# A per-pixel Gaussian blur: both image halves blurred in alternation on the two column strips of TensorE, weight sums by a product with ones

### Which function is being tuned?

```python
# per image: x is 64 channels x 256 x 256, float32
h   = relu(einsum('chw,co->ohw', x, w1) + b1)                # 32 hidden values per pixel
ks  = relu(einsum('ohw,o->hw', h, w2) + b2) * 20.0 + 1.0     # one width per pixel
wgt = exp(-gauss / (2 * (ks / 3) ** 2))                      # 81 taps per pixel, gauss = u*u + v*v
wgt = wgt / sum(wgt over the 81 taps)
low = sum over 81 taps of shifted(x) * wgt[tap]              # the same weights for all channels
enhanced = x + low
x = (enhanced - mean(enhanced)) / sqrt(var(enhanced) + 1e-5) # per channel
# then layer 1: 3x3 filters made from x, applied to x, leaky relu, a dense 3x3 conv, + x
```

### Which lines change?

- `blur` now works on a whole pair: at each of its 9 steps it issues the product for the upper half (output partitions 0-63) and then that for the lower half (64-127). Before, all 9 steps of one half came ahead of those of the other.
- The path for weight sums is gone (`tap_argument`, `tap_weights`, `tap_sum`, the old `weight_sums`, `sum_reciprocal`, `spread_r`, `keep_r`). In its place TensorE multiplies the weights, in band-matrix form, by a 128x64 matrix of ones: four float32 products with 512 columns per pair, the halves again in alternation. ScalarE makes the inverse as exp(-ln(sum)).
- Widths: ScalarE takes over the clamp, the square and the conversions to bf16, GpSimd the subtractions, VectorE keeps the reciprocal.
- The buffers for weights are 3 pairs in place of 4 units. GpSimd takes 3 of 8 arguments, as before.
- Transfers: all of `x` (bands 4 to 15, 1 MB each) is now issued ahead of the first `xt` load of the loop. Before, `x` of band n+4 was issued just ahead of the four `xt` loads of band n+2. The weights of layer 1's dense convolution are loaded at the end of the stage; their place serves as a buffer until then.

```diff
@@ sync
+            for n in range(4, NBAND):
+                load_x(n)
             for n in range(NBAND - 1):
-                if n + 4 < NBAND:
-                    load_x(n + 4)
                 for q in range(NQ):
-                    sp.wait_ge(bands_done, UB * n + 2 * q + 2)
+                    sp.wait_ge(low_ready, NQ * n + q + 1)
                     load_xt(n + 2, q)
+            sp.wait_ge(ksum_done, NM)
+            sp.dma_start(l1c[:, WCONV_AT:], l1_const[:, WCONV_AT:]).then_inc(wconv_in, 16)
@@ tensor
-                moving = band[:, g % NBAND_BUF].rearrange("p g k o -> p (g k o)")
-                for j in range(*blocks):
+                for j in range(NJ):
+                    if j == NJ - 1 and q + 1 < NQ:
+                        pe.wait_ge(*xt_loaded(n, q + 1))
                     lo, hi = max(0, 128 * j - 64), min(128 * NG, 128 * j + 64)
                     out_lo, out_hi = max(0, 64 * (j - 1)), min(64 * NG, 64 * (j + 1))
-                    mm = pe.matmul(low_ps[m % 2][C * s:C * s + C, out_lo:out_hi], xt_sb[:, NG * q + j, s, :],
-                                   moving[:, lo:hi], start=(j == 0), stop=(j == NJ - 1), skip_group_check=True)
+                    for s in range(2):
+                        moving = band[:, m % PAIR_BUF, s].rearrange("p g k o -> p (g k o)")
+                        mm = pe.matmul(low_ps[m % 2][C * s:C * s + C, out_lo:out_hi], xt_sb[:, NG * q + j, s, :],
+                                       moving[:, lo:hi], start=(j == 0), stop=(j == NJ - 1), skip_group_check=True)
+                mm.then_inc(low_ready, 1)
+
+            def weight_sums(m):
+
+                if m:
+                    pe.wait_ge(ln_done, m)
+                else:
+                    pe.wait_ge(hmax_done, 10)
+                for k in range(2):
+                    for s in range(2):
+                        mm = pe.matmul(sum_ps[C * s:C * s + C, :], ones_64[:, :], band[:, m % PAIR_BUF, s, :, k, :],
+                                       start=(k == 0), stop=(k == 1), skip_group_check=True)
+                mm.then_inc(sum_ready, 1)
+
+            def pair_step(m):
+
+                blur(m)
+                weight_sums(m)
+                if m % NQ == 0 and m // NQ + 1 < NBAND:
+                    turn_parts(m // NQ + 1)
+                if m + 3 < NM:
+                    for s in range(2):
+                        spread_a(2 * (m + 3) + s)
+                if m + FIRST_PAIRS < NM:
+                    hidden(m + FIRST_PAIRS)
@@ scalar
+            def sum_inverse(m):
+
+                act.wait_ge(sum_ready, m + 1)
                 if m >= 2:
                     act.wait_ge(blur_done, m - 1)
+                act.activation(r_sb[:, m % 2], sum_ps[:, :], ACT.Ln).then_inc(ln_done, 1)
+                act.wait_ge(ln_done, m + 1)
+                act.activation(r_sb[:, m % 2], r_sb[:, m % 2], ACT.Exp, scale=-1.0).then_inc(r_done, 1)
+
+            def pair_step(m):
+
+                after = m // NQ + 2
+                if m % NQ == 3 and after < NBAND:
+                    split_hi(after)
+                if m + 2 < NM and on_pool(2 * m + 5):
+                    keep_a(2 * m + 5)
+                if m:
+                    sum_inverse(m - 1)
+                if m + 1 < NM:
+                    weights(2 * m + 3)
+                if m % NQ == 2 and after < NBAND:
+                    widths(after)
+                if m + 2 < NM:
+                    weights(2 * m + 4)
+                if m % NQ == 3 and after < NBAND:
+                    split_mid(after)
@@ vector
+            def pair_step(m):
+
+                if m % NQ == 1 and m // NQ + 1 < NBAND:
+                    keep_parts(m // NQ + 1)
+                if m + 2 < NM:
+                    argument(2 * m + 4)
+                if m:
+                    normalised_blur(m - 1)
+                if m + 2 < NM and not on_pool(2 * m + 5):
+                    argument(2 * m + 5)
+                if m + 11 < NM:
+                    hidden_max(m + 11)
+                if m + 10 < NM:
+                    hidden_sum(m + 10)
+                if m >= 2:
+                    statistics(m - 2)
...
@@ gpsimd
+            def pair_step(m):
+
+                if m % NQ == 0 and m // NQ + 1 < NBAND:
+                    width_last(m // NQ + 1)
+                if m + 2 < NM and on_pool(2 * m + 5):
+                    argument(2 * m + 5)
+                if m:
+                    enhance(m - 1)
+                if m + 11 < NM:
+                    hidden_weigh(m + 11)
+                if m % NQ == 3 and m // NQ + 2 < NBAND:
+                    width_residue(m // NQ + 2)
```

More of the change, by code:

```diff
@@ L46 @@
 NV = 2 * NT * NQ
[L47 to L52, removed]
+PAIR_BUF = 3
 NABC = 3
-POOL_UNITS = (1, 3, 7)
+FIRST_PAIRS = 12
+POOL_QUARTERS = (0, 1, 3)
 XB = BAND * W
@@ L93 @@
                          ("mlp2", TAPS * MID), ("pair", 256), ("wconv", CTAPS * 128))
+WCONV_AT = L1_COLS["wconv"].start
 BITS_COLS, BITS_N = _columns(("sel_a", NV), ("ident", 128))
@@ L147, in build @@
         w2b1, h12 = columns(45, HID), columns(77, MID)
-        eps_c, scratch_c = columns(89, 1), columns(90, 1)
+        eps_c, ks_one_c = columns(89, 1), columns(90, 1)
         work = sb("work", [128, 15840])
@@ L160, in build @@
         xt_sb = carve(TILES * 128).rearrange("p (j s c) -> p j s c", j=TILES, s=2)
-        band_f = carve(NBAND_BUF * 1024)
-        band = band_f.rearrange("p (n g k o) -> p n g k o", n=NBAND_BUF, g=NG, k=2)
+        band = carve(PAIR_BUF * 2048).rearrange("p (n s g k o) -> p n s g k o", n=PAIR_BUF, s=2, g=NG, k=2)
         x_last = carve(XB)
-        a_sb = carve(512)
+        a_sb = carve(2 * 512).rearrange("p (n f) -> p n f", n=2)
         r_sb = carve(2 * 512).rearrange("p (n f) -> p n f", n=2)
         blurred = carve(2 * 512).rearrange("p (n f) -> p n f", n=2)
[L167 to L173, removed]
+        hm = l1c[:, L1_COLS["wconv"]][:, 0:512].rearrange("p (n f) -> p n f", n=2)
+        a_st = carve(2 * 64)[0:AROWS, :].bitcast(BF16).rearrange("p (n o) -> p n o", n=2)
+        a_parts = carve(48).bitcast(BF16).rearrange("p (g v) -> p g v", g=GROUPS)
+        ksum, ka, kb, a_pix, res_pix = (carve(NV) for _ in range(5))
         at = 0
@@ L253, in band_input, with hidden_bank @@
             return E[:, r0:r0 + BAND, :].rearrange("p r w -> p (r w)")[:, 0:XB]
-        def hidden_bank(n, q):
-            return h_ps if n > 1 else first_h_ps[q] if n == 0 else first_h_ps[q % 2]
+        def hidden_bank(m):
+            return first_h_ps[m % 4] if m < 8 else banks[7] if m == 9 else banks[0]
         def on_pool(g):
-            return g >= UB and g % UB in POOL_UNITS
+            return g >= 4 and g % 2 == 1 and g // 2 % NQ in POOL_QUARTERS
         def pool_units(g):
@@ L346, in _, with hidden @@
         def _(pe):
-            def hidden(n, q):
-                m = NQ * n + q
+            def hidden(m):
+                n, q = divmod(m, NQ)
                 if n == 0:
@@ L381, in spread_a @@
                                    start=True, stop=True)
                 mm.then_inc(abc_ready, 1)
[L384 to L410, removed]
-                moving = band[:, g % NBAND_BUF].rearrange("p g k o -> p (g k o)")
-                for j in range(*blocks):
+            def blur(m):
+                n, q = divmod(m, NQ)
+                pe.wait_ge(exp_done, 2 * m + 2)
+                pe.wait_ge(*xt_loaded(n, q))
+                if m < 2:
+                    pe.wait_ge(hmax_done, 7 + m)
+                if m >= 2:
+                    pe.wait_ge(blur_done, m - 1)
+                for j in range(NJ):
+                    if j == NJ - 1 and q + 1 < NQ:
+                        pe.wait_ge(*xt_loaded(n, q + 1))
@@ L486, in _ @@
             pe.wait_ge(mlp_in, 16)
[L487 to L490, removed]
+            for m in range(8):
+                hidden(m)
             pe.wait_ge(bits_in, 16)
-            turn_parts(0, 0)
-            for u in range(3):
-                spread_a(0, u)
-            for q in range(2, NQ):
-                hidden(1, q)
-            spread_a(0, 3)
-            for n in range(NBAND):
-                band_steps(n)
+            turn_parts(0)
+            for g in range(3):
+                spread_a(g)
+            hidden(8)
+            hidden(9)
+            spread_a(3)
+            hidden(10)
+            spread_a(4)
+            spread_a(5)
+            hidden(11)
+            pe.wait_ge(ones_done, 2)
+            for m in range(NM):
+                pair_step(m)
             pe.wait_ge(mv_done, 1)
@@ new lines, in split_hi, with split_mid, keep_a @@
+            def split_hi(n):
+                act.wait_ge(a_ready, n + 1)
+                if n:
+                    act.wait_ge(parts_turned, n)
+                act.activation(a_parts[:, 0], a_pix, ACT.Copy).then_inc(hi_done, 1)
+            def split_mid(n):
+                act.wait_ge(res_done, n + 1)
+                act.activation(a_parts[:, 1], res_pix, ACT.Copy).then_inc(mid_done, 1)
```

(195 more changed lines are left out.)

241 lines of the change are left out of this document (58 added, 183 removed).

### What does the profiler show before the change?

How to read it: one execution, slowest core, us unless ns; L and a number is a source line. 1 busy time by engine, 2 the same in 40 slices (tenths; PEclk the granted TensorE clock), 3 DMA queues, 4 the chain that set the end, 5 groups by cost and what they waited for, 6 DMA issues and landing times.

```text
span 1015.5 us, 18569 instructions; the slowest of 8 cores (1006.2 to 1015.5 us)
## 1 busy us (share of the span) xinstructions
PE 967.5 (95%) x6142; PEld 633.4 (62%) x6142; DVE 877.2 (86%) x1610; ACT 649.1 (64%) x1606; POOL 801.6 (79%) x740
## 2 busy tenths in 40 slices
PE   4999999999999999499999999999999999999996
PEld 4888888888888878345455555555555555554542
DVE  3699999999999987688999999999899999999993
ACT  1667777777776776246666667666666667655553
POOL 3367777777777776378988889988888889988895
PEclk9999999999999999559999999999999999999999
DMA  8423223222331111000111111111111111111112
GB/s 209 141 85 96 86 85 94 88 86 89 104 111 50 50 49 35 10 1 18 25 32 32 32 32 32 32 32 27 27 32 32 32 31 33 32 32 26 28 32 52
DMA packets 19498, 54.57 MB, mean 54 GB/s; under 512 B 3678, under 2 KB 4190, under 8 KB 17482
## 3 DMA queue, kind: packets, MB, share of 16 engines
q1 hardware_dynamic: 19114, 53.11, 19.2%
q10 hardware_dynamic: 288, 0.27, 0.1%
HBM read 36.33 MB, written 16.78 MB: 52 GB/s over the span
## 4 chain that ended last, share of the span: by engine, by line
POOL 31%; issue 30%; PE 17%; DVE 12%; ACT 8%; DMA 1%; POOLq 0%; SPq 0%; DVEq 0%
POOL work L1184 19%; PE bank L415 9%; POOL work L1190 7%; PE bank L358 4%; ACT work L547 3%; DVE work L765 3%; ACT work L573 2%; POOL work L1164 2%; POOL work L1158 2%; DVE work L746 2%; PE bank L379 2%; DMA image<-in_x 1%; ACT work L554 1%; DVE work L811 1%; POOL work L1173 1%
## 5 line engine op out<-in xcount | busy, mean ns | idle before, releaser
L480 PE MATMUL bank<-work,l1c 128*128 128x512 f32 x768 | 398.8, 602 | 0.7 <-ACT work L639 0.7
L927 DVE TENSOR_TENSOR work<-bank,image 128x512 f32<-128x512 f32 x520 | 349.1, 683 | 54.4 <-PE bank L465 53.1
L1184 POOL TENSOR_TENSOR work<-work 128x512 f32<-128x512 f32 x260 | 327.7, 1271 | 57.8 <-DVE work L927 57.8
L415 PE MATMUL bank<-work 128*64 128x128 f32 (+1 forms) x2304 | 269.4, 268 | 0.7 <-DVE work L811 0.7
L415 PEld LDWEIGHTS bank<-work 128*64 128x64 f32 x2304 | 230.6, 138 | 18.1 <-issue 1.5
L465 PE MATMUL bank<-work,sel_sf 108*128 108x512 bf16 x585 | 197.7, 393 | 2.2 <-DVE work L927 1.1
L480 PEld LDWEIGHTS bank<-work,l1c 128*128 128x128 f32 x768 | 142.2, 192 | 59.4 <-issue 27.1
L573 ACT ACTIVATE work<-work 128x1024 f32<-128x1024 f32 x128 | 134.3, 1049 | 52.2 <-DVE work L802 50.3
L465 PEld LDWEIGHTS bank<-work,sel_sf 108*128 108x128 bf16 x585 | 57.8, 99 | 149.4 <-DVE work L927 74.3
L1124 POOL TENSOR_TENSOR work<-l0c,work 128x1024 f32<-128x1024 f32 x45 | 106.2, 2361 | 30.8 <-PE bank L415 28.9
L650 ACT ACTIVATE work<-bank,l1c 64x256 f32<-64x256 f32 x256 | 119.1, 465 | 11.3 <-PE bank L480 9.0
(11 more groups left out here) (116 smaller groups left out, 1242.5 us busy)
## 6 DMA issues: line engine op xcount, KB each, us to landing
out<-work SPq DMA_DIRECT2D x128, 128.0 KB, 2.4
image<-in_x SPq DMA_DIRECT2D x14, 1024.0 KB, 6.5
work<-in_xt SPq DMA_DIRECT2D x51, 256.0 KB, 3.4
work<-in_xt SPq DMA_DIRECT2D x17, 288.0 KB, 3.9
image<-in_x SPq DMA_DIRECT2D x4, 256.0 KB, 6.9
work<-in_x SPq DMA_DIRECT2D x1, 1024.0 KB, 5.3
l1c<-in_l_const SPq DMA_DIRECT2D x1, 596.5 KB
image<-image SPq DMA_DIRECT2D x2, 128.0 KB, 2.5
```

The source lines that it names most:

```text
L415: mm = pe.matmul(low_ps[m % 2][C * s:C * s + C, out_lo:out_hi], xt_sb[:, NG * q + j, s, :], moving[:, lo:hi], start=(j == 0), stop=(j == N ...
L480: mm = pe.matmul(conv_ps[k % 2][:, :], wconv_sb[:, t, :], y1[:, (k - 1 + pair) % YSLOTS, :, dx:dx + W], start=(t == 0), stop=(t == CTAPS - 1))
L927: dve.tensor_tensor(dst.rearrange("p (r w) -> p r w", w=W), spread_ps[t % 3][:, :].rearrange("p (r w) -> p r w", w=W), E[:, r0:r0 + 2, dx: ...
L1184: pool.tensor_tensor(acc, products[0], products[1], ALU.add).then_inc(suma_done, 1)
```

### What were the times without the change?

| what | value |
| --- | --- |
| time, median of 3 runs | 1018.56 us (1016.73 to 1020.35) |
| the profiled execution: its time, its span | 1017.32 us, 1015.5 us |
| busy over the span: PE, PEld, DVE, ACT, POOL | 967.5, 633.4, 877.2, 649.1, 801.6 us |
| first and last start of a blur product (L415) | 31.1 us, 405.4 us |
| 200 to 300 us: busy PE, DVE, ACT, POOL | 98.06, 91.07, 72.08, 75.97 us |
| granted TensorE clock from 200 to 300 us | 1.00 |
| 200 to 300 us: DMA share, rate | 0.30, 90 GB/s |
| 420 to 470 us: busy PE, granted clock | 46.67 us of 50, 0.61 |

### Faster or slower?

Run time went down by 3.5%.

The changed kernel takes 982.14 us (median of 4 runs, 981.72 to 982.58) against 1018.03 us before, a ratio of 0.9645 with a 95% interval of 0.9626 to 0.9664. That is 36 us less, where 6.6 us less was forecast (1012 against 1018.6 us), and it lies outside the forecast range. Of the four runs with the loads of `x` put back into the loop (median 964.03 us), one took 995.32 us, with two cores of one die near 993 us at a lower granted clock, and the other three, by which its ratio goes, 961.12 to 964.15 us. The other experiments are one run each.

The account below looks back on a forecast made before the run. The prediction took TensorE to bound the first stage (98.06 us busy of 100), the only stage that can move. Its terms: 1018.6 - 19 (pairs) + 11 (wait for tiles) + 2 (tail) = 1012 us, 8 times in 10 between 993 and 1029.

Parts of the forecast that it names:

- Alternation brings the blur of a pair near half: First stage, TensorE: both column strips work at once, so a pair's blur falls from 3.9 to 1.9 us, saving 2.0.
- the small spread: First stage, TensorE: the bf16 spread that the products with ones replace, said to be almost hidden, under 0.1 us.
- The sums as products with ones cost 1.75 us a pair: First stage, TensorE: four float32 products, 8 instructions of 0.43 us, halved by the strips, 1.75 us with a start.
- Net per pair about -0.3 us, from 5.74: First stage, TensorE: a pair falls from 5.74 to 5.4 us, which over 60 pairs gives -19 us.
- the hidden layer: First stage, TensorE, each pair: its eight instructions stay at 1.0 us.
- VectorE falls to about 3.9 us a pair, and TensorE stays the bound: First stage: VectorE falls from 5.2 to about 3.9 us a pair, ScalarE and GpSimd near 4, TensorE still the bound.
- 12.6 MB of `x` ahead of the window tiles in the queue cost 11 us: Before band 1: band 2's window tiles land near 70 to 76 us, TensorE idles and wakes at a lower clock, +11 us.
- The longer tail (sums, logarithm, exponential) adds 2 us: Tail of the first stage: the longer chain of sums, logarithm and exponential adds 2 us.

### Why was the prediction wrong?

The direction was right and the size was not: 6.6 us less were forecast, 36 us were measured.

**Main cause, outright.** The time fell because a pair of units now takes TensorE 5.10 us on average in place of 5.92. What carries it most is that products for the two halves of the output partitions run at once when they alternate: with the alternation of the blur alone undone the kernel took 1065.96 us, 84 us more than the changed kernel and 49 us more than the kernel before took on the same chip (1016.75 us). TensorE was the bound before (98.06 us busy of 100, from 200 to 300 us) and is so after (100.00). Against these 48 us gained in the pairs stands a wait of 17.1 us for a transfer, which the change brought with it.

**"Alternation brings the blur of a pair near half": right in its outcome.** The blur's 36 instructions and the small spread beside them took 4.01 us and take 1.81; 3.9 to 1.9, and under 0.1 for the spread, had been forecast. But only 1.5 us of these 2.2 are the alternation (blur and sums took 5.11 us without it, 3.63 with it). The rest comes from running the blur in one stretch: without alternation but in one stretch it took 3.29 us, in the four stretches of the kernel before 4.01 with the small spread.

The Trainium skill, in "TensorEngine Tiling (Array Packing)", section Key Properties, says that different tiles of the array load and multiply independently, and that a change of tiling mode drains TensorE. The traces are in line with both: the blur is 1.5 us shorter in alternation, and with the two full-width spreads put back between the parts of the alternating blur a pair took 0.55 us longer.

**"The sums as products with ones cost 1.75 us a pair": right.** They take 1.82.

**"Net per pair about -0.3 us, from 5.74": this is the step that failed.** Measured: -0.82, from 5.92 to 5.10. Its sum was -2.0 for the blur, less than -0.1 for the small spread, and +1.75 for the new sums; everything else in a pair was put at no change. Measured, blur and small spread gave -2.20 and the sums +1.82, close to that. Two terms were missing. First, the two full-width spreads of widths fell from 0.65 to 0.46 us by standing next to each other: -0.19. With the order put back a pair took 0.55 us longer and the kernel 1008.89 us. Second, the pace of the kernel before was read from one pair of 5.74 us, but a band of four took 23.67 us, 5.92 a pair. Once a band TensorE waited for the last part of the inverse sums, a chain of small steps on VectorE, and that pair took 6.52 us. The change removes this chain and one of two turns a band: -0.24 a pair (5.92 less 5.74, and 0.09 for the turn in the pair that was read, less the 0.03 by which the average after is above 5.07). With -0.01 for the hidden layer the terms add up to -0.82. The sums' own path thus cost TensorE more than the small spread that the prediction set against the products with ones.

**"VectorE falls to about 3.9 us a pair, and TensorE stays the bound": right.** VectorE has 3.6 us of work a pair (70.55 us busy of 100), and TensorE is busy throughout. With 1.0 of the 1.8 us taken off VectorE given back as extra statistics (91 us busy of 100 again) the kernel took 977.91 us and a pair 5.07, so being busy at that share did not slow it. All 1.8 us would be 5.4 us a pair by the busy shares of the kernel before, over TensorE's 5.07; that this would bind is an estimate and was not run. With alternation alone put on the kernel before, and the old path for sums and the split of widths left as they were, it took 1055.26 us: TensorE waited 25.5 of 100 us, up to 3.65 us in each band for the last part of the sums and about 1 us in most pairs for the hidden layer's maximum, and part of the time it ran at the lower clock. So alternation paid only together with the rest of the change; how much of this loss came from where that run placed the blur stays open.

**"12.6 MB of `x` ahead of the window tiles in the queue cost 11 us": right.** TensorE stood idle for 17.1 us and band 1 began at 74.2 us, inside the 70 to 76 forecast and 11.9 us later than before. With the loads of x put back into the loop the wait was gone and the kernel took 964.03 us.

**"The longer tail (sums, logarithm, exponential) adds 2 us": too much.** From the end of the last pair's products to the first spread of layer 1 it is 19.6 us before and 20.0 after, so 0.4 us.

**The sum.** From the start of band 1 to the end of the stage's products the kernel before took 343.2 us (62.3 to 405.5) and the kernel after 295.3 (74.2 to 369.5): 47.9 us less, where 19 were forecast; then 11.9 later at band 1 and 0.4 in the tail, which leaves 35.6, the difference of the spans.

### What carries over to other kernels?

Before a pace is read from a timeline, take it over a whole period of the loop's longest pattern, here a band of four pairs, and not from one clean pass: the pass with the wait may be the one that the change removes. Products that use half of the array's columns are cheap when they stand together and the halves meet; count what a switch between them and full-width products costs, since here the same instructions in another order were worth 27 us. And look at what stands in a transfer queue ahead of the first load that the pipeline needs: a prefetch of everything cost 18 us that its loop form did not.

### What did the hardware show that was not expected?

- Two float32 products with 512 columns each, for different halves of the output partitions, ran at once even when four instructions for one half were issued ahead of the four for the other (eight in 1.87 us, each 0.43 us long by the distance of the loads). With the blur not in alternation, the first product of the sums started at 207.14 us, ahead of three blur products that were issued before it and started from 207.24. The Trainium skill, in "TensorE: Matmul & The Clock Gate", section Part 3, The mechanism, says that matmuls start and end strictly in program order. In that order the first instruction for the second half could not start ahead of the fourth for the first, and these eight would have needed 3.0 us (seven times 0.43, an estimate), so here the measurements differ and decide.
- With 18 instructions in a row for one half most of that is lost: the blur in such runs took 3.29 us in place of 1.81.
- One and the same subtraction on VectorE (L765, 128x32) took 0.17 us for the widths at 233.75 us of the kernel before and 1.71 us for the sums at 229.43, where TensorE then waited for it. Why was not followed up.
- With alternation alone on the kernel before, TensorE idled for 25.7 of 100 us in waits of at most 3.65 us, and the granted clock of that stretch was 0.85; in the kernel before it idled for 1.9 us of 100, and the clock was 1.00.
